# Query projection of a fused attention and expert kernel: x split and turned by DMA, half-precision parts, and two lower halves of p in one GpSimd instruction

## The chip, the cores and the metric

The kernel runs on one core of one Trainium2 chip. The metric is the device time in microseconds (us) of one execution; less is better. Three runs of the kernel before gave 261.17, 262.82 and 263.23 us, a median of 262.82 us. Engines are named as the profile names them: PE is TensorE, DVE VectorE, ACT ScalarE, POOL GpSimd, SP SyncE, whose queue (SPq) issues every DMA here.

## The reference

x and the context are 16 batches of 128 tokens by 1024, f32. H is 16 heads, the head width is 64 and L is 64.

```
xn   = (x - mean(x)) / sqrt(var(x) + 1e-5)
Cq   = xn @ Wq_d            # 1024 -> 128
Ckv  = ctx @ Wkv_d          # 1024 -> 64
g    = (Cq @ W_qk) per head # 128 -> 16 x 64
attn = softmax(g . Ckv / 8) # per head, 128 x 128 tokens
x    = x + attn @ (Ckv @ Wv_u per head)
y    = layernorm(x); route to one of 8 experts by the largest logit
x    = x + logit * (y @ A_e) @ B_e      # rank 16
```

The result must be close enough to f32 that the choice of the expert holds. So most products are made of half-precision parts: a value is split into a hi part (its f16 rounding) and a lo part (the rest, again f16), and three matmuls are accumulated, hi by hi, hi by lo and lo by hi.

## The kernel before

One batch b is one iteration. Batches overlap: in iteration i PE works at the keys, heads, maxima, scores and values of batch i-1, at the outputs (p by v) of batch i-2, at the experts of batch i-3 and i-4, and at the query of batch i. The order in which each engine takes its work is written out by hand in a function `iteration(i)` of each engine, and semaphores alone join the engines. Each engine, and SP's queue, takes its instructions strictly in that order, so a wait holds all that stands behind it.

What a batch passes through, with the names of tiles and lines:

- SP loads x and the context into rings of four (L228, L236), turns the context's hi and lo parts by DMA transpose (cT_hi L242, cT_lo L248) and stores results (L255).
- DVE takes statistics of x (L443, L445). POOL makes mean and 1/deviation of them (L307, L308, L310) and the normalised xn in f32 (`normal_x`, L347).
- PE turns xn with eight f32 transposes (L935, in two halves between `outputs` stages), ACT copies them from PSUM bank pair T to xT (L712, twice), and PE makes the query with eight f32 products, each recorded as two matmuls (`queries`, L957). ACT and DVE split it into q_hi (L718) and q_lo (L458).
- keys (L971 to L973), the key twice and turned (L724, L980, L731, L471), heads (L991 to L993), split into g_hi and g_lo (L737, L464).
- maxima (L1008) in two halves, each reduced by DVE (L489), turned by PE (L1017, `maxima_turned`), copied by ACT (nmaxT, L752). scores (L1041 to L1050) in two halves in the bank pair D, exp by ACT (prob, L758, four per batch), p_hi by ACT (L764, four) and p_lo by POOL (`p_low`, L378, four).
- values (L1026, L1027) go to the pair T and are split by ACT and DVE (v_hi L745, v_lo L479). outputs (L1077 to L1079) has stages 0 to 3, one for each quarter of p; DVE divides by the sums (`attention_output`, L522 to L529) and POOL adds x (`residual`, y_sb, L385).
- y is turned on PE in f32 (L1090) and split (L770, L451), then come the experts (L1106 to L1108), routing on DVE (L539 to L555) and the way out (L1129 to L1133, L571).

PSUM is scarce: xn's transposes, the heads, the values, y's transposes and the experts' output all go through the two banks of T, in turn. So `x_transposes`, `heads`, `values`, `y_transposes` and `experts_out` each wait until the user before has been split out of its bank. The bank M holds in turn the query, the key, the turned maxima and the last two heads' output.

The first iterations also prepare the weights once: hi and lo parts of Wkv, W_qk, the expert matrices (a_f turned in `expert_weights`, its mean taken in `expert_means`) and B (`output_weights`).

Of the kernel before, what the change touches and what calls it, by code (L numbers as in the profile page):

```python
# [20 lines left out]
def xattn_ffn_kernel(nc, x, ctx_in, w_q, w_qk, w_kv, w_v, route_w, a_w, b_w, out):  # L21
# [11 lines left out]
    C = E // P  # L33
# [12 lines left out]
    AS = 64.0  # L46
    SOFT = 1.0 / (WS * L ** 0.5)
# [4 lines left out]
    with ExitStack() as stack:  # L52
# [10 lines left out]
        wq = sb("wq", [P, C, LQ], f32)  # L63
# [8 lines left out]
        a_f = sb("a_f", [P, E], f32)  # L72
# [6 lines left out]
        b_f = sb("b_f", [P, NX, C, R], f32)  # L79
        b_p = sb("b_p", [P, C, NX, R], f32)  # L80
# [9 lines left out]
        xn = sb("xn", [P, 2, E], f32)  # L90
        xT = sb("xT", [P, C, P], f32)
# [31 lines left out]
        o_out = sb("o_out", [P, 2, E], f32)  # L123
        bn = sb("bn", [P, 2, 6], f32)
# [27 lines left out]
        x0_scale, x0_half = sem("x0_scale"), sem("x0_half")  # L152
        xT_mm2, xT_ready2 = sem("xT_mm2"), sem("xT_ready2")
# [54 lines left out]

        def y_bank(b):

            return D if b == NB - 1 else T
# [12 lines left out]
        def _(sp):  # L224
# [24 lines left out]

            def store(b):  # L250
# [12 lines left out]
            sp.dma_start(wq[:], w_q.rearrange("(c p) n -> p c n", p=P)).then_inc(wq_in, 16)  # L263
# [6 lines left out]
            sp.dma_start(a_f[:], a_w.rearrange("e r d -> (e r) d")).then_inc(a_in, 16)  # L270
            sp.dma_start(r_f[:], route_w).then_inc(a_in, 16)
            sp.dma_start(b_f[:], b_w.rearrange("e (p c) r -> p e c r", p=P)).then_inc(b_in, 16)
# [21 lines left out]
        def _(pool):  # L294
# [37 lines left out]
            nc.gpsimd.memset(mean[:], 1.0 / E).then_inc(consts, 1)  # L332
            for e in range(NX):
# [5 lines left out]
            def normal_x(b):  # L339
                if not live(b) or b == 0:  # L340
                    return
                if b == 1:
                    pool.wait_ge(x0_half, 1)
# [4 lines left out]
                                        ALU.add, ALU.mult).then_inc(xn_ready, 1)  # L348

# [30 lines left out]

            def residual(b, k):
# [11 lines left out]
            def output_weights():  # L393
                pool.wait_ge(b_in, 16)
                nc.gpsimd.tensor_scalar(b_p[:].rearrange("p c e r -> p e c r"), b_f[:], BS, 0.0,
# [6 lines left out]
            def iteration(i):  # L402
                scale_y(i - 5)
                residual(i - 4, 0)
                residual(i - 4, 1)
                p_low(i - 3, 0)
                p_low(i - 3, 1)
                if i == 3:
                    expert_weights_low()
                if i != 2:  # L410
                    normal_x(i - 1)
                p_low(i - 3, 2)
                p_low(i - 3, 3)
                if i == 2:
                    output_weights()
                if i == 1:
                    normal_x(1)
                if i == 3:
                    c_low(2)
                if i != 2:  # L420
                    c_low(i)
# [14 lines left out]
        def _(dve):  # L436
            def x_statistics(b):
                if live(b):
                    arrived(dve, x_in, b, RING)
                    wait(dve, x_stat, b)  # L440
                    wait(dve, xn_ready, b - 1)
# [12 lines left out]
            def q_low(b):  # L454
                if live(b):
                    dve.wait_ge(qhi_ready, b + 1)
                    wait(dve, g_mm2, 2 * b)
                    nc.vector.tensor_tensor(q_lo[:], M[:, 0:P], q_hi[:], ALU.subtract).then_inc(qlo_ready, 1)  # L458
# [135 lines left out]
            def centred_weights():  # L594
                dve.wait_ge(a_mid, 3)
                dve.wait_ge(m_mm, 1)
                dve.wait_ge(consts, 1 + 1 + 2 + NX + 3)
                nc.vector.tensor_tensor(ar[:, :, 0:HR], ar_raw[:], S[:, 0:HR].unsqueeze(1).broadcast_to([P, C, HR]),
                                        ALU.subtract).then_inc(a_ready, 1)

# [26 lines left out]
            def iteration(i):  # L627
                maximum(i - 2, 0)
                g_low(i - 2, 1)
                maximum(i - 2, 1)  # L630
                if i == 2:
                    value_weights()
                result(i - 5, 0)
# [4 lines left out]
                v_low(i - 2, 1)  # L638
                if i == 2:
                    centred_weights()  # L640
# [5 lines left out]
                y_turned_low(i - 3, 0)  # L646
                x_statistics(i)
# [3 lines left out]
                w_low(i - 4)  # L651
# [631 lines left out]
```

## Time and profile before

| | us |
|---|---|
| median of three runs | 262.82 |
| time of the profiled execution | 262.48 |
| its span in the trace | 260.6 |

| engine | busy us | share of the span |
|---|---|---|
| PE | 244.4 | 94% |
| DVE | 208.4 | 80% |
| ACT | 196.5 | 75% |
| POOL | 195.6 | 75% |

The busy share is the time in which an engine had an instruction under way. "Idle before" in a group of instructions is the time in which the engine had nothing under way just before them, and the arrow names what ended that. A duration is that of one instruction by itself; instructions of one engine overlap by some 0.1 us, so the distance between two starts can be less than a duration. The chain of waits is followed back from the last instruction and is cut into pieces of time that don't overlap; its pieces are what a stage costs on the path.

### The profile page before, as it was taken

To read this page: it belongs to the slowest core of one execution; us is meant where nothing else is said; L and a number is where in the kernel's file an instruction comes from. 1 tells how busy PE (TensorE), PEld (TensorE's weight loads), DVE (VectorE), ACT (ScalarE), POOL (GpSimd) and SP (SyncE) were. 2 spreads that over 40 slices of the span, in tenths; PEclk is the share of its full clock that TensorE was granted. 3 is DMA by queue.
4 is the path that set the end of the run, shared out by engine and by line. 5 is a ranking of instruction groups with operands and counts; after the bars stand their busy time and mean duration, and the time that the engine had idled before them with its cause. 6 is when DMAs were issued, how large, how long until landed. Compare 5 with 4: busy or idle time off the path is not lost.

```text
span 260.6 us, 9088 instructions
## 1 busy us (share of the span) xinstructions
PE 244.4 (94%) x3428; PEld 193.8 (74%) x3428; DVE 208.4 (80%) x415; ACT 196.5 (75%) x413; POOL 195.6 (75%) x231
## 2 busy tenths in 40 slices
PE   7868979999999999999999999999999999999873
PEld 7855857877787868788787878787877878775651
DVE  2394776788798888888897979888888979779984
ACT  1658768797897969696978879696969696886651
POOL 7348399988878788889888787888898888555152
PEclk9999999999999999999999999999999999999999
DMA  7999118944458655362744644553827340102005
GB/s 243 330 289 253 70 32 163 232 121 139 123 186 120 186 135 191 87 209 72 177 151 125 198 128 165 150 177 101 218 49 202 45 121 6 80 3 84 2 22 222
DMA packets 42363, 36.54 MB, mean 140 GB/s; under 512 B 33608, under 2 KB 35656, under 8 KB 42320
## 3 DMA queue, kind: packets, MB, share of 16 engines
q1 hardware_dynamic: 42320, 35.95, 50.4%
q8 instruction: 28, 0.46, 0.7%
q14 instruction: 15, 0.12, 0.2%
HBM read 19.69 MB, written 8.39 MB: 108 GB/s over the span
## 4 chain that ended last, share of the span: by engine, by line
PE 82%; DVE 6%; ACT 4%; POOL 3%; issue 3%; DVEq 0%; POOLq 0%; ACTq 0%
PE M L957 10%; PE T L1090 5%; PE T L935 5%; PE D L1041 4%; PE D L1008 3%; PE S L1106 3%; PE T L991 3%; PE T L1026 3%; PE S L1108 3%; PE S L1107 3%; PE O L1208 3%; PE D L1050 3%; PE T L993 2%; PE T L992 2%; PE D L1043 2%
## 5 line engine op out<-in xcount | busy, mean ns | idle before, releaser
L378 POOL TENSOR_TENSOR p_lo<-prob,p_hi 128x512 f16<-128x512 f32 x60 | 69.3, 1157 | 13.2 <-ACT p_hi L764 12.6
L489 DVE TENSOR_REDUCE nmax<-D 128x8 f32<-128x1024 f32 x32 | 39.1, 1223 | 2.4 <-PE D L1008 0.6
L385 POOL TENSOR_TENSOR y_sb<-x_sb,o_sb 128x512 f32<-128x512 f32 x30 | 37.9, 1284 | 2.5 <-DVE o_sb L529 2.3
L764 ACT ACTIVATE p_hi<-prob 128x512 f16<-128x512 f32 x64 | 39.7, 627 | 0.0
L758 ACT ACTIVATE prob<-D 128x512 f32<-128x512 f32 x64 | 37.7, 598 | 1.4 <-PE D L1050 1.4
L479 DVE TENSOR_TENSOR v_lo<-T,v_hi 128x512 f16<-128x512 f32 x32 | 22.0, 693 | 17.2 <-ACT v_hi L745 15.6
L957 PEld LDWEIGHTS M<-xT,wq 128*128 128x128 f32 x256 | 30.9, 192 | 3.0 <-issue 1.0
L957 PE MATMUL M<-xT,wq 128*128 128x128 f32 x256 | 31.2, 275 | 0.8 <-ACT xT L712 0.8
L371 POOL TENSOR_TENSOR c_lo<-c_sb,c_hi 128x1024 f16<-128x1024 f32 x15 | 32.0, 2137 | 0.0
L1077 PE MATMUL O<-v_hi,p_hi 128*128 128x65 f16 x224 | 27.2, 194 | 0.8 <-POOL p_lo L378 0.4
L1078 PE MATMUL O<-v_lo,p_hi 128*128 128x65 f16 x224 | 27.3, 193 | 0.0
L1079 PE MATMUL O<-v_hi,p_lo 128*128 128x65 f16 x224 | 27.0, 192 | 0.0
L464 DVE TENSOR_TENSOR g_lo<-T,g_hi 128x512 f16<-128x512 f32 x32 | 22.1, 691 | 3.3 <-ACT g_hi L737 1.2
L1077 PEld LDWEIGHTS O<-v_hi,p_hi 128*128 128x128 f16 x224 | 21.5, 98 | 3.1 <-DVE p_lo L496 0.8
L443 DVE BATCH_NORM_STATS2 bn<-x_sb 128x6 f32<-128x512 f32 x32 | 20.4, 680 | 4.2 <-DMA x_sb<-in_x_dram 4.2
L1106 PE MATMUL S<-ar_hi,yT_hi 128*128 128x137 f16 x120 | 23.3, 226 | 0.3 <-DVE yT_lo L451 0.3
L991 PE MATMUL T<-q_hi,wqk_hi 128*128 128x128 f16 x128 | 23.3, 220 | 0.3 <-DVE wqk_lo L617 0.3
L451 DVE TENSOR_TENSOR yT_lo<-T,yT_hi 128x512 f16<-128x512 f32 x30 | 20.6, 691 | 3.3 <-ACT yT_hi L770 1.8
L1108 PE MATMUL S<-ar_hi,yT_lo 128*128 128x137 f16 x120 | 23.2, 224 | 0.0
L1107 PE MATMUL S<-ar_lo,yT_hi 128*128 128x137 f16 x120 | 23.2, 223 | 0.0
L992 PE MATMUL T<-q_lo,wqk_hi 128*128 128x128 f16 x128 | 23.1, 219 | 0.0
L993 PE MATMUL T<-q_hi,wqk_lo 128*128 128x128 f16 x128 | 23.1, 219 | 0.0
(169 smaller groups left out, 800.2 us busy)
## 6 DMA issues: line engine op xcount, KB each, us to landing
x_sb<-in_x_dram SPq DMA_DIRECT2D x16, 512.0 KB, 3.5
c_sb<-in_ctx_dram SPq DMA_DIRECT2D x16, 512.0 KB, 4.6
out_dram<-o_out SPq DMA_DIRECT2D x15, 512.0 KB, 2.9
wq<-in_L_xattn_Wq_d_dram SPq DMA_DIRECT2D x1, 512.0 KB, 6.0
wqk_f<-in_L_xattn_W_qk_dram SPq DMA_DIRECT2D x1, 512.0 KB, 7.3
wv_f<-in_L_xattn_Wv_u_dram SPq DMA_DIRECT2D x2, 256.0 KB, 8.0
a_f<-in_L_ffn_A_dram SPq DMA_DIRECT2D x1, 512.0 KB
b_f<-in_L_ffn_Bw_dram SPq DMA_DIRECT2D x1, 512.0 KB, 10.4
```

Source lines behind the costliest of these rows:

```text
L371: nc.gpsimd.tensor_tensor(c_lo[:, b % 2, :], c_sb[:, b % RING, :], c_hi[:, b % 2, :], ALU.subtract).then_inc(clo_ready, 1)
L378: nc.gpsimd.tensor_tensor(p_lo[:, g, :], prob[:, g, :], p_hi[:, g, :], ALU.subtract).then_inc(plo_ready4, 1)
L385: nc.gpsimd.tensor_tensor(y_sb[:, b % RING, half(k)], x_sb[:, b % RING, half(k)], o_sb[:, b % 2, half(k)], ALU.add).then_inc(y_ready2, 1)
L489: nc.vector.tensor_reduce(nmax[:, :, G4 * j:G4 * j + G4], D[:].rearrange("p z (h t) -> p z h t", t=P), AX.X, ALU.max, negate=True).then_in ...
L758: nc.scalar.activation(prob[:, g, :], D[:, g % 2, :], ACT.Exp, scale=SOFT).then_inc(prob_ready4, 1)
L764: nc.scalar.activation(p_hi[:, g, :], prob[:, g, :], ACT.Copy).then_inc(phi_ready4, 1)
L957: last = nc.tensor.matmul(M[:, 0:P], wq[:, c, :], xT[:, c, :], start=(c == 0), stop=(c == C - 1))
L991: nc.tensor.matmul(g, w[0], q_hi[:], start=True, stop=False)
L1077: nc.tensor.matmul(o, hi, v_hi[:, b % 2, h, :], start=True, stop=False)
L1106: nc.tensor.matmul(s, yT_hi[:, c, :], ar_hi[:, c, :], start=(c == 0), stop=False)
L1107: nc.tensor.matmul(s, yT_hi[:, c, :], ar_lo[:, c, :], start=False, stop=False)
L1108: last = nc.tensor.matmul(s, yT_lo[:, c, :], ar_hi[:, c, :], start=False, stop=(c == C - 1))
```

## The change

For batches 0 and 1 the query is made as before. For batch 2 and later x isn't normalised before it is projected. ACT rounds x as it lies to x_hi (`x_high`, 128x1024), POOL takes the rest (`x_low`, 128x1024, two inputs), and two DMA transposes on SP's queue turn both. PE makes 24 f16 matmuls of wq_hi, wq_lo, xT_hi and xT_lo. The mean is taken out by the weights: a column's mean is subtracted from Wq once at the start (`query_means` on PE, `query_weights` on DVE, ACT and POOL). 1/deviation of each token is turned and spread over the partitions by one f32 PE transpose (`row_scale`), copied by ACT into r_bc, and multiplied into the query by DVE (`q_scaled`). POOL's small instructions on x's statistics go from three to two.

The third and fourth p_lo of a batch are one POOL instruction (`p_low_pair`, 128x1024). The order of the work on every engine is written anew. Several weight tiles now lie inside other tiles.

```diff
 # SP queue
+            def turn_x(b, parts, ready, turned, arrived):
+                if live(b) and b >= 2:
+                    sp.wait_ge(ready, b - 1)
+                    if b >= 4:
+                        sp.wait_ge(q_mm, b - 1)
+                    sp.dma_start_transpose(turned[:, b % 2, :, :], parts[:, b % 2, :]).then_inc(arrived[b % 2], 16)
...
+                if i != 3:
+                    turn_x_lo(i - 1)
                 turn_hi(i)
                 store(i - 5)
+                if i == 2:
+                    turn_x_hi(2)
+                    turn_x_lo(2)
                 turn_lo(i)
+                if i != 2:
+                    turn_x_hi(i)
 # POOL
+            def scale_x(b):
+                if live(b) and b >= 2:
+                    pool.wait_ge(x_stat, b + 1)
+                    wait(pool, r_mm, b - 2)
...
+                    nc.gpsimd.tensor_scalar(part[:, 1:2], stat[:, 1:2], 1.0, EPS, ALU.mult, ALU.add).then_inc(x_ln, 1)
...
+                    nc.gpsimd.tensor_tensor(part[:, 2:3], part[:, 1:2], powers[:, 0:1], ALU.pow).then_inc(r_ready, 1)
+            def x_low(b):
...
+                    nc.gpsimd.tensor_tensor(x_lo[:, b % 2, :], x_sb[:, b % RING, :], x_hi[:, b % 2, :],
+                                            ALU.subtract).then_inc(xlo_ready, 1)
+            def query_weights():
+                pool.wait_ge(wqhi_ready, 1)
+                nc.gpsimd.tensor_tensor(wq_lo[:], wq_c, wq_hi[:], ALU.subtract).then_inc(wqlo_ready, 1)
+            def p_low_pair(b, g):
+                if live(b) and b < NB - 1:
+                    pool.wait_ge(phi_ready4, 4 * b + g + 2)
...
+                    nc.gpsimd.tensor_tensor(p_lo[:, g:g + 2, :], prob[:, g:g + 2, :], p_hi[:, g:g + 2, :],
+                                            ALU.subtract).then_inc(plo_ready4, 2)
...
                 residual(i - 4, 1)
+                if i == 4:
+                    c_low(3)
                 p_low(i - 3, 0)
                 p_low(i - 3, 1)
+                x_low(i - 1)
                 if i == 3:
+                    query_weights()
                     expert_weights_low()
-                if i != 2:
-                    normal_x(i - 1)
-                p_low(i - 3, 2)
-                p_low(i - 3, 3)
+                scale_x(i - 1)
+                p_low_pair(i - 3, 2)
 # DVE
+            def q_scaled(b):
+                if live(b) and b >= 2:
+                    dve.wait_ge(q_mm, b + 1)
+                    dve.wait_ge(rbc_ready, b - 1)
+                    nc.vector.tensor_tensor(q_bank(b), M[:, 0:P], r_bc[:], ALU.mult).then_inc(qs_ready, 1)
...
                 maximum(i - 2, 0)
+                k_low(i - 2)
                 g_low(i - 2, 1)
...
                 v_low(i - 2, 0)
-                v_low(i - 2, 1)
...
                 routed(i - 4)
+                q_scaled(i - 1)
                 q_low(i - 1)
+                if i != 2:
+                    v_low(i - 2, 1)
...
                 g_low(i - 1, 0)
-                k_low(i - 1)
 # ACT
                 y_variance(i - 5)
+                row_scale(i - 2)
...
+                if i > 3:
+                    x_high(i - 1)
                     exp_full(i - 3, 0)
                     v_high(i - 3, 0)
+                    v_high(i - 3, 1)
                     exp_full(i - 3, 1)
                     exp_high(i - 3, 0)
-                    v_high(i - 3, 1)
...
+                    x_high(2)
+                    query_weights()
                     output_weights()
                     expert_weights_high()
                 q_high(i - 2)
...
                 k_high(i - 2)
+                exp_high(i - 3, 2)
+                if i > 3:
+                    exp_high(i - 3, 3)
+                g_high(i - 2, 1)
                 if i > 2:
                     c_high(i)
 # PE
+            def queries_of_parts(b):
...
+                    pe.wait_ge(xThi_in[b % 2], 16 * (b // 2))
+                    pe.wait_ge(xTlo_in[b % 2], 16 * (b // 2))
+                    pe.wait_ge(om_ready, b - 1)
+                    for c in range(C):
+                        nc.tensor.matmul(M[:, 0:P], wq_hi[:, c, :], xT_hi[:, b % 2, c, :], start=(c == 0), stop=False)
+                        nc.tensor.matmul(M[:, 0:P], wq_hi[:, c, :], xT_lo[:, b % 2, c, :], start=False, stop=False)
+                        last = nc.tensor.matmul(M[:, 0:P], wq_lo[:, c, :], xT_hi[:, b % 2, c, :], start=False,
+                                                stop=(c == C - 1))
+            def row_scale(b):
+                if live(b) and b >= 2:
+                    pe.wait_ge(r_ready, b - 1)
+                    freed(0, (out_ready2, b - 4), (glo_ready2, b - 1))
+                    nc.tensor.transpose(T[:, 0, 0:P], ln[:, 0, 2:3].broadcast_to([P, P]), ident[:]).then_inc(r_mm, 1)
...
                 heads(i - 1, 0)
-                outputs(i - 2, 0)
                 keys_turned(i - 1)
...
                 experts(i - 3, 0)
+                outputs(i - 2, 0)
                 maxima(i - 1, 0)
...
+                maxima_turned(i - 1)
                 outputs(i - 2, 2)
-                maxima_turned(i - 1)
...
                     outputs(i - 2, 3, slice(0, 2))
-                    x_transposes(i, 0)
                     outputs(i - 2, 3, slice(2, 4))
-                    x_transposes(i, 1)
...
+                    row_scale(i)
                     scores(i - 1, 0)
                     values(i - 1, 0)
                     values(i - 1, 1)
...
-                queries(i)
+                if i < 2:
+                    queries(i)
+                else:
+                    queries_of_parts(i)
                 y_transposes(i - 2, 0)
                 scores(i - 1, 1)
```

## Rows read from the trace of the kernel before

**Rows 1.** The page: engine, busy us (share of the span), instructions.

```profile
PE 244.4 (94%) x3428; PEld 193.8 (74%) x3428; DVE 208.4 (80%) x415; ACT 196.5 (75%) x413; POOL 195.6 (75%) x231
```

**Rows 2.** Busy us of each engine in one period of the steady stretch.

```profile
core 0: us, PE busy (x) PEld busy (x) DVE busy (x) ACT busy (x) POOL busy (x), PEclk, DMA share, GB/s
119.61:133.89 14.28, 14.28 (x216) 11.38 (x213) 12.35 (x26) 11.78 (x25) 12.03 (x14) 1.00 0.58 150
```

**Rows 3.** The chain of waits in that period: start us, us, what.

```profile
122.69 0.03 PE O L1077
...
122.78 0.14 PE M L1017
...
123.11 0.49 PE T L935 x4
...
126.22 1.78 PE M L957 x16
...
130.85 0.06 PE T L991
...
131.46 0.06 PE T L993
```

**Rows 4.** Groups by line: busy us, mean ns, idle before.

```profile
L371 POOL TENSOR_TENSOR c_lo<-c_sb,c_hi 128x1024 f16<-128x1024 f32 x15 | 32.0, 2137 | 0.0
...
L347 POOL TENSOR_SCALAR xn<-x_sb,ln 128x1024 f32<-128x1024 f32 x15 | 17.9, 1194 | 1.6
...
L712 ACT ACTIVATE xT<-T 128x512 f32<-128x512 f32 x32 | 17.3, 591 | 1.2 <-PE T L935 1.1
...
L701 ACT ACTIVATE c_hi<-c_sb 128x1024 f16<-128x1024 f32 x15 | 15.7, 1050 | 0.0
...
L752 ACT ACTIVATE nmaxT<-M 128x128 f16<-128x128 f32 x16 | 4.4, 277 | 15.2 <-PE M L1017 15.2
...
L526 DVE TENSOR_TENSOR o_sb<-M,rsum 128x128 f32<-128x128 f32 x16 | 4.7, 291 | 0.5
...
L479 DVE TENSOR_TENSOR v_lo<-T,v_hi 128x512 f16<-128x512 f32 x32 | 22.0, 693 | 17.2 <-ACT v_hi L745 15.6
```

**Rows 5.** POOL in order of time through the period: start us, us, idle before.

```profile
119.61 2.36 POOL L378 TENSOR_TENSOR p_lo<-prob,p_hi 128x512 f16<-128x512 f32 x2 [0.23 <-ACT p_hi L764]
...
124.52 0.19 POOL L357 TENSOR_SCALAR ln<-ysq 128x1 f32<-128x1 f32 x1 [0.46 <-ACT squares L782]
...
125.53 2.52 POOL L385 TENSOR_TENSOR y_sb<-x_sb,o_sb 128x512 f32<-128x512 f32 x2 [0.19 <-DVE o_sb L529]
...
129.67 1.16 POOL L378 TENSOR_TENSOR p_lo<-prob,p_hi 128x512 f16<-128x512 f32 x1 [0.50 <-ACT p_hi L764]
131.39 0.19 POOL L307 TENSOR_SCALAR ln<-mv 128x1 f32<-128x1 f32 x1 [0.56 <-issue]
```

**Rows 6.** ACT in order of time after the turned maxima of a period.

```profile
137.24 0.28 ACT L752 ACTIVATE nmaxT<-M 128x128 f16<-128x128 f32 x1 [0.98 <-PE M L1017]
...
139.54 0.60 ACT L758 ACTIVATE prob<-D 128x512 f32<-128x512 f32 x1
140.09 0.60 ACT L745 ACTIVATE v_hi<-T 128x512 f16<-128x512 f32 x1
```

**Rows 7.** DMA transposes: median us to landing; the DMA share while one runs alone.

```profile
cT_hi<-c_hi SPq DMA_TRANSPOSE x15, 3.1
cT_lo<-c_lo SPq DMA_TRANSPOSE x15, 3.9
...
134.30:136.30 2.00, 2.00 (x25) 1.25 (x24) 1.79 (x3) 0.89 (x3) 1.95 (x3) 1.00 0.68 131
```

**Rows 8.** ACT in order of time: the opening, and nmaxT of batches 2 and 15.

```profile
34.81 0.63 ACT L764 ACTIVATE p_hi<-prob 128x512 f16<-128x512 f32 x1
...
51.20 0.28 ACT L752 ACTIVATE nmaxT<-M 128x128 f16<-128x128 f32 x1 [0.68 <-PE M L1017]
...
237.03 0.28 ACT L752 ACTIVATE nmaxT<-M 128x128 f16<-128x128 f32 x1 [0.98 <-PE M L1017]
```

More of the change, by code:

```diff
@@ L46, in xattn_ffn_kernel @@
     AS = 64.0
+    QS = 32.0
     SOFT = 1.0 / (WS * L ** 0.5)
@@ L123, in xattn_ffn_kernel @@
         o_out = sb("o_out", [P, 2, E], f32)
+        x_hi = sb("x_hi", [P, 2, E], f16)
+        x_lo = sb("x_lo", [P, 2, E], f16)
+        xT_hi = sb("xT_hi", [P, 2, C, P], f16)
+        xT_lo = sb("xT_lo", [P, 2, C, P], f16)
+        wq_hi = sb("wq_hi", [P, C, LQ], f16)
+        wq_lo = sb("wq_lo", [P, C, LQ], f16)
+        mean_q = sb("mean_q", [P, P], f32)
+        r_bc = sb("r_bc", [P, P], f32)
+        wq = y_sb[:, 0, :].rearrange("p (c n) -> p c n", n=LQ)
+        wq_c = y_sb[:, 1, :].rearrange("p (c n) -> p c n", n=LQ)
+        xT = y_sb[:, 2, :].rearrange("p (c t) -> p c t", t=P)
+        b_f = y_sb[:, 3, :].rearrange("p (e c r) -> p e c r", e=NX, r=R)
+        b_p = o_sb[:, 0, :].rearrange("p (c e r) -> p c e r", c=C, r=R)
+        a_f = o_sb[:, 1, :]
+        xn = o_out
         bn = sb("bn", [P, 2, 6], f32)
@@ L248, in turn_lo, with turn_x_hi, turn_x_lo @@
                     sp.dma_start_transpose(cT_lo[:, b % 2, :, :], c_lo[:, b % 2, :]).then_inc(cTlo_in[b % 2], 16)
+            def turn_x(b, parts, ready, turned, arrived):
[4 more added lines that the diff above has]
+                    sp.dma_start_transpose(turned[:, b % 2, :, :], parts[:, b % 2, :]).then_inc(arrived[b % 2], 16)
+            def turn_x_hi(b):
+                turn_x(b, x_hi, xhi_ready, xT_hi, xThi_in)
+            def turn_x_lo(b):
+                turn_x(b, x_lo, xlo_ready, xT_lo, xTlo_in)
             def store(b):
@@ L440, in x_statistics @@
                     wait(dve, x_stat, b)
-                    wait(dve, xn_ready, b - 1)
+                    wait(dve, xn_ready, min(b - 1, 2))
+                    wait(dve, r_ready, b - 3)
                     for k in range(2):
@@ L958, in queries, with query_means, row_scale @@
                     last.then_inc(q_mm, 1)
+            def queries_of_parts(b):
+                if live(b):
+                    if b == 2:
+                        pe.wait_ge(wqlo_ready, 1)
+                    pe.wait_ge(xThi_in[b % 2], 16 * (b // 2))
[6 more added lines that the diff above has]
+                                                stop=(c == C - 1))
+                    last.then_inc(q_mm, 1)
+            def query_means():
+                pe.wait_ge(consts, 1 + 1 + 2 + NX + 4)
+                for c in range(C):
+                    last = nc.tensor.matmul(S[:, 2 * P:3 * P], mean_q[:], wq[:, c, :], start=(c == 0), stop=(c == C - 1))
+                last.then_inc(wq_mm, 1)
+            def row_scale(b):
+                if live(b) and b >= 2:
+                    pe.wait_ge(r_ready, b - 1)
+                    freed(0, (out_ready2, b - 4), (glo_ready2, b - 1))
+                    nc.tensor.transpose(T[:, 0, 0:P], ln[:, 0, 2:3].broadcast_to([P, P]), ident[:]).then_inc(r_mm, 1)
             def keys(b):
```

118 lines of the change are left out of this document (76 added, 42 removed).

## The prediction

> **What bounds it now.** I read the page's busy shares first: PE has by far the largest [rows 1]. A share is an average, so I then took one period of the steady stretch, from one pair of p_lo on POOL to the next. It lasts 14.28 us; PE is busy in all of it, DVE for 12.35, POOL for 12.03 and ACT for 11.78 us [rows 2]. The chain of waits in that period is made of PE pieces alone, one behind the other [rows 3]. So PE's own work sets the period, and work taken off PE is worth its full time until another engine or a handover comes due. From nmaxT of batch 2 (51.20) to that of batch 15 (237.03) there are 13 periods of 14.29 us [rows 8]. These 13 are where the change acts evenly; what lies ahead of them is told apart, and the 23.6 us behind them hold no query.
>
> **PE, removed.** Eight f32 transposes, in two pieces of four of which one is 0.49 us: 0.98. Eight f32 products in one piece: 1.78. Together 2.76 us a period [rows 3].
>
> **PE, added.** 24 f16 matmuls of 128 columns. In the heads, twelve start from 130.85 to 131.46, eleven steps, 0.0555 us each [rows 3]; 24 cost 1.33. One f32 transpose (`row_scale`), like L1017, 0.14 [rows 3]. PE's floor is 14.28 - 2.76 + 1.33 + 0.14 = 12.99. A first matmul of another kind can cost 0.1 more, so I take 13.1.
>
> **ACT.** Out go two xT of 591 ns, in come x_hi, taken as c_hi, its form, 1.05, and r_bc, taken as nmaxT, 0.28 [rows 4]: 11.78 - 1.18 + 1.33 = 11.9 us. **DVE** gets `q_scaled`, taken as L526, which also multiplies 128x128 out of PSUM, 0.29 [rows 4]: 12.6 us. Both stay under the floor.
>
> **POOL.** This is the engine to watch. In the period it waits 0.23, 0.46, 0.19, 0.50 and 0.56 us, 1.94 in all [rows 5], so its work with the gaps between instructions is 12.34. Out go xn, 1.19 [rows 4], and one small instruction, 0.19 [rows 5]. In comes x_lo, two inputs and 128x1024 like c_lo: 2.14 [rows 4]. The pair of p_lo is of c_lo's form too, 2.14, where the two of now take 2.36 [rows 4, 5]; 0.22 saved. Sum 12.34 - 1.19 - 0.19 + 2.14 - 0.22 = 12.88 us, only 0.2 under PE. The price of the pair is bounded by 2.14 below and 2.36 above; I take 2.14, the row of the same form. The two-input instruction takes 1.79 times the one-input one of equal size [rows 4].
> The Trainium skill (GPSIMD Engine Reference, Performance versus the Vector engine) gives about 2.6 cycles an element for a two-input tensor_tensor against about 1.8 for a tight loop, and puts it at the read port. An estimate from that figure is 2.2 us for 1024 elements; with it at c_lo, x_lo and the pair, the POOL sum would be 13.1 us, level with PE. The trace speaks for 2.14.
>
> **Handovers.** PE's order is fixed, so I followed one period from the start of nmaxT. Now the first exp starts 2.30 later and v_hi 0.55 after that [rows 6]. On ACT, xT (starts about 1.0 us apart from the exp) gives way to r_bc and x_hi, 0.2 + 0.95 in distances of starts: v_hi starts at about 3.0, is done at 3.6, v_lo (0.69 [rows 4]) at 4.3. `y_transposes` of the next half needs that bank. PE reached the query 3.44 us after L1017 [rows 3]; in the new order `outputs` 2 (12 pieces of 0.03, 0.37) lies behind L1017 too, the transposes don't, so the new query begins at 3.44 + 0.37 - 0.98 + 0.14 = 2.97 and ends at 4.30, or 4.1 counted from nmaxT. PE thus waits about 0.2 us. The two v_hi in a row also push exp 1 to about 4.5 to 5; scores 1 are due at 4.3 + 0.44 and just about find it. DVE's x statistics and g_lo end within 0.2 us of when the next maxima are ready. I charge 0.25 for all this: period 13.35 us, gain 0.94 a period. The bounds are 13.1 (no wait at all) and 13.7 (below).
>
> **DMA.** Two more transposes a period. One alone held the 16 DMA engines for 0.68 of 2.00 us, 1.36 us [rows 7]; the share goes from 0.58 x 14.28 = 8.3 us to 11.0 of 13.35, or 0.82. They land in 3.1 to 3.9 us [rows 7]. x_lo is ready some 9.7 us after nmaxT (POOL: y_sb from 2.9 [rows 5], then two p_lo and x_lo), and its transpose is due at 13.35 + 2.8 = 16.1, so 6.5 us are left for 3.9. x_hi is early by a period. On SP's queue `turn_x_lo` stands ahead of `turn_hi`, whose c_hi comes 2 us later, and `turn_x_hi` ahead of the next load of x, whose y_sb comes later still; neither holds a transfer that was ready. Cost: nothing, covered by those 6.5 us; if they are used up, PE waits for the excess each period.
>
> **The opening.** Once, weights of Wq are prepared: 8 f32 matmuls on PE (as L957, 1.8 us, mostly where it waits for the first maxima), 128x1024 on DVE (about 1.3), wq_hi on ACT (1.05), wq_lo on POOL (2.14). ACT and PE come some 0.5 us late to batch 1. The critical one is POOL: its instructions in order from the last p_hi of batch 0, which now stands behind c_hi (34.81 [rows 8] + 0.95 + the rounding of p_hi, about 35.9 with the rest), are pair 2.14, c_lo 2.14, a wait 0.5, y_sb 2.52, c_lo 2.14, two p_lo 2.32, x_lo 2.14, small ones 0.9, pair 2.14: it ends at 52.8. That pair is wanted by `outputs` 2 just after the turned maxima, whose nmaxT was at 51.20 [rows 8]. So the 13 periods begin about 1.6 us late. Bounds: nothing, if POOL catches up, and 3.
>
> **Sum.** 260.6 + 1.6 - 13 x 0.94 = 250.0 of span. The profiled execution took 262.48, 1.9 over its span, and the median of the runs, 262.82, is 0.3 above that: 250.0 + 2.2 = 252 us.
>
> **Rivals.**
> A, the forecast: period 13.35, bounds 13.1 and 13.55; with an opening between 0 and 3 that is 248 to 255. Chance 0.52.
> B, DVE takes over as the pacemaker. It has 12.6 us of work, and its waits for v_hi [rows 4], for the last outputs and now for q_hi lie between q_scaled and q_lo. With 1.1 us of waits, about what it has now in v_lo and rsum, the period is 13.7: 260.6 + 1.6 - 13 x 0.59 + 2.2 = 256.7. For it: q_low waits for ACT behind q_scaled, and the maxima of the next batch wait for DVE. Against: distances between DVE's starts are less than the durations, so 12.6 is an upper figure. Chance 0.25.
> C, transposes come late. From a landing of about 7.5 us, twice the row of cT_lo, the excess of 1 us brings the period back to 14.3: 260.6 + 1.6 + 2.2 = 264. Against: the DMA share is 0.58 [rows 2] and SP's queue is mostly idle. Chance 0.08.
> D, slower: POOL becomes the bound and keeps its waits. Its 12.88 us of work plus the 1.94 it waits now make 14.82, and 13 x 0.53 + 1.6 more: 260.6 + 8.5 + 2.2 = 271 us. It decides from 1.4 us of waits on. For it: `residual` waits for DVE and `scale_y` for ACT as before, and the pair waits for the later p_hi. Against: x_lo is put where POOL waited 0.56 for the statistics and takes a value that ACT made long before, and p_hi 2 and 3 now stand one behind the other on ACT. Chance 0.08.
> E, better than PE's floor with the opening: below 248, since each f32 transpose among f16 matmuls also slows its neighbours. Chance 0.07.
>
> **Range and chances.** 248 to 260 takes in A, B and the room up to C, some 0.82. About 1% is what a measurement can tell from no change: 260.2 to 265.4. Faster 0.84 (A, B, E), same 0.09 (C and the edge of B), slower 0.07 (D).
>
> **What would show it.** The profile after should have PE busy nearly throughout the steady stretch, with nmaxT of batch 2 at 52 to 53 and then every 13.35 us; L1090 waiting some 0.2 us for v_lo; the 24 query matmuls in 1.3 to 1.4 us; POOL busy over 12.5 us a period with under 0.6 of waits; no PE wait for a transpose of x. If p_lo releases PE's outputs each period, D is at work; if PE's maxima wait for DVE's nmax, B. The forecast is wrong if the period is 13.7 or more, or if PE's pieces for the query sum to over 1.6 us.

## The result, and the profile after

The changed kernel takes 253.47 us, the median of four runs (252.69 to 254.18), against 262.26 for the kernel before beside it (four runs, 261.17 to 263.23). The ratio is 0.9653, with a 95% interval of 0.9621 to 0.9684: 3.5% faster. The forecast was 252, and 248 to 260. The profiled execution took 254.18 us with a span of 252.4; its forecast was a span of 250.0. So 2.4 us of span are to be explained, and this section shows where they sit.

The page of the changed kernel: the engines' busy time as in [rows 1], the granted clock in 40 slices, and the shares of the chain that ended last.

```profile
PE 233.9 (93%) x3458; PEld 178.9 (71%) x3458; DVE 209.4 (83%) x430; ACT 194.9 (77%) x414; POOL 205.5 (81%) x204
...
PEclk9999995999999999999999999999999999999999
...
PE 76%; ACT 9%; DVE 8%; issue 4%; POOL 1%; DVEq 0%; ACTq 0%; POOLq 0%
```

PE has 10.5 us less work than in [rows 1] and is still the busiest; POOL has 9.9 us more. One slice has the clock at 0.5; that one was not foreseen.

The steady stretch first. nmaxT of batch 2 and of batch 15, in ACT's order of time (start, us, idle before), answer to [rows 8]:

```profile
53.97 0.28 ACT L858 ACTIVATE nmaxT<-M 128x128 f16<-128x128 f32 x1 [0.69 <-PE M L1152]
...
228.86 0.28 ACT L858 ACTIVATE nmaxT<-M 128x128 f16<-128x128 f32 x1 [0.99 <-PE M L1152]
```

Thirteen periods lie between them, 174.89 us, so one is 13.45 where it was 14.29. Behind the last come 23.5 us, as before. The 13 periods gained 10.9 us; the stretch ahead of batch 2 lost 2.8 (53.97 against 51.20).

One such period, in the columns of [rows 2]:

```profile
134.68:148.13 13.45, 13.27 (x216) 10.13 (x213) 12.35 (x27) 11.52 (x26) 12.60 (x12) 1.00 0.88 198
```

PE is no longer busy in all of it. The chain of waits through a period (start, us, what) shows the one place where it stands, in the form of [rows 3]:

```profile
123.86 0.23 PE T L1167
124.12 0.61 ACT v_hi L851
124.76 0.70 DVE v_lo L555
125.46 0.14 issue
125.59 0.63 PE T L1230 x4
```

L1166 and L1167 make the values in the two banks of T, ACT and DVE split them out, and only when the first bank is split may PE put the transposes of y (L1230) there. The chain names the last L1167 ahead of v_hi, but v_hi of the first bank does not need that one. ACT had no idle time before it; it came when ACT's order let it, behind x_hi and the first exp:

```profile
122.69 1.05 ACT L805 ACTIVATE x_hi<-x_sb 128x1024 f16<-128x1024 f32 x1
123.64 0.59 ACT L864 ACTIVATE prob<-D 128x512 f32<-128x512 f32 x1
124.12 1.09 ACT L851 ACTIVATE v_hi<-T 128x512 f16<-128x512 f32 x2
```

The query's 24 matmuls run beside ACT and DVE. They start at 123.91; the last starts at 125.20 and makes way 0.06 later. From 125.26 to 125.59 PE stands: 0.33 us a period. 13.45 - 0.33 = 13.12 is what PE's own work takes. (The 13.27 of the row above also counts the time in which the last query matmul runs out.)

POOL in order of time through the same period, in the form of [rows 5]:

```profile
122.79 0.19 POOL L417 TENSOR_SCALAR ln<-ysq 128x1 f32<-128x1 f32 x1 [0.48 <-ACT squares L888]
123.07 0.55 POOL L424 TENSOR_TENSOR ln<-ln,powers 128x1 f32<-128x1 f32 x1
123.75 2.53 POOL L452 TENSOR_TENSOR y_sb<-x_sb,o_sb 128x512 f32<-128x512 f32 x2
126.29 2.28 POOL L438 TENSOR_TENSOR p_lo<-prob,p_hi 128x512 f16<-128x512 f32 x2
128.53 2.15 POOL L403 TENSOR_TENSOR x_lo<-x_sb,x_hi 128x1024 f16<-128x1024 f32 x1
```

Of its five waits of before, 1.94 us, one is left, 0.48. The groups by line, in the form of [rows 4], give the prices that had to be taken from neighbours:

```profile
L445 POOL TENSOR_TENSOR p_lo<-prob,p_hi 128x1024 f16<-128x1024 f32 x15 | 31.9, 2130 | 4.7 <-issue 2.5 <-ACT p_hi L870 2.3
L438 POOL TENSOR_TENSOR p_lo<-prob,p_hi 128x512 f16<-128x512 f32 x30 | 34.2, 1163 | 1.0 <-ACT p_hi L870 0.9
...
L403 POOL TENSOR_TENSOR x_lo<-x_sb,x_hi 128x1024 f16<-128x1024 f32 x14 | 30.0, 2145 | 1.3 <-ACT x_hi L805 1.3
```

x_lo takes 2.145 us and the pair 2.130, both as c_lo did [rows 4]. The Trainium skill (GPSIMD Engine Reference, Performance versus the Vector engine) gives about 2.6 cycles an element, from which the estimate was 2.2 us; the trace is 2 to 3% under it.

The opening. POOL around batch 0's pair and the next residual, then batch 1's pair:

```profile
36.48 2.12 POOL L445 TENSOR_TENSOR p_lo<-prob,p_hi 128x1024 f16<-128x1024 f32 x1 [2.26 <-ACT p_hi L870]
38.55 2.13 POOL L431 TENSOR_TENSOR c_lo<-c_sb,c_hi 128x1024 f16<-128x1024 f32 x1
41.91 2.50 POOL L452 TENSOR_TENSOR y_sb<-x_sb,o_sb 128x512 f32<-128x512 f32 x2 [1.23 <-DVE o_sb L605]
...
51.72 2.13 POOL L445 TENSOR_TENSOR p_lo<-prob,p_hi 128x1024 f16<-128x1024 f32 x1
```

The first pair waits 2.26 us for the fourth p_hi. Behind it POOL has one long gap, the 1.23 us ahead of y_sb, up to the end of batch 1's pair at 53.85, and nmaxT of batch 2 is at 53.97. PE, meanwhile, in order of time (two matmuls behind waits, then two of 512 columns):

```profile
36.78 0.33 PE L1152 MATMUL M<-ident,nmax 128*128 128x128 f32 x1 [1.37 <-DVE nmax L565]
38.66 0.24 PE L1217 MATMUL O<-v_hi,p_hi 128*128 128x65 f16 x1 [1.55 <-POOL p_lo L445]
...
40.76 0.64 PE L1183 MATMUL D<-g_lo,k_hi 64*128 64x512 f16 x2
```

The same two matmuls of L1183 take 0.38 us at 122.29. From 37 to 38 us the granted clock is 0.53 on average, and from there to 43.9 it is at the lower of its two levels, 1.2 GHz instead of 2.4; in busy time by stretches (columns of [rows 2]; the clock is the third figure from the end):

```profile
37.00:38.00 1.00, 0.11 (x1) 0.00 (x0) 0.00 (x0) 0.28 (x1) 1.00 (x1) 0.53 0.06 16
...
39.00:40.00 1.00, 1.00 (x23) 1.00 (x20) 0.00 (x0) 0.00 (x0) 1.00 (x1) 0.50 0.00 0
...
44.00:45.00 1.00, 1.00 (x22) 1.00 (x20) 0.58 (x1) 0.93 (x2) 1.00 (x2) 1.00 0.88 307
```

Ahead of the fall PE had stood 0.41 us until 35.02 and 1.37 until 36.78. An average of 0.53 over 37 to 38 us means 0.06 us at the higher level and the rest at half of it, so the clock fell at about 37.06. That is while L1152 was still under way (36.78 to 37.11), and before the wait of 1.55 us began. The Trainium skill (TensorE: Matmul & The Clock Gate, What's actually happening) says that a monitor sets the clock by how busy PE has been recently; a fall behind two waits agrees.

### The profile page after: what moved, and what is told of

The parts are those of the page before. It is cut to its first block, busy times and chain, and to the rows that moved or that the text cites. A ratio compares the mean times of both kernels' runs of the same rounds, so it can differ in the third digit from the quotient of the medians.

```text
span 252.4 us, 9197 instructions
## 1 busy us (share of the span) xinstructions
PE 233.9 (93%) x3458; PEld 178.9 (71%) x3458; DVE 209.4 (83%) x430; ACT 194.9 (77%) x414; POOL 205.5 (81%) x204
## 4 chain that ended last, share of the span: by engine, by line
PE 76%; ACT 9%; DVE 8%; issue 4%; POOL 1%; DVEq 0%; ACTq 0%; POOLq 0%
PE T L1230 6%; PE D L1143 4%; PE D L1181 4%; PE T L1166 3%; PE S L1246 3%; PE T L1126 3%; DVE v_lo L555 3%; ACT v_hi L851 3%; PE T L1167 3%; PE S L1248 3%; PE S L1247 3%; PE D L1190 3%; PE O L1356 3%; PE D L1183 3%; PE O L1217 3%
## 5 line engine op out<-in xcount | busy, mean ns | idle before, releaser
L452 POOL TENSOR_TENSOR y_sb<-x_sb,o_sb 128x512 f32<-128x512 f32 x30 | 37.9, 1288 | 2.9 <-DVE o_sb L605 1.2
L445 POOL TENSOR_TENSOR p_lo<-prob,p_hi 128x1024 f16<-128x1024 f32 x15 | 31.9, 2130 | 4.7 <-issue 2.5
L438 POOL TENSOR_TENSOR p_lo<-prob,p_hi 128x512 f16<-128x512 f32 x30 | 34.2, 1163 | 1.0 <-ACT p_hi L870 0.9
L403 POOL TENSOR_TENSOR x_lo<-x_sb,x_hi 128x1024 f16<-128x1024 f32 x14 | 30.0, 2145 | 1.3 <-ACT x_hi L805 1.3
L1217 PE MATMUL O<-v_hi,p_hi 128*128 128x65 f16 x224 | 26.2, 196 | 2.0 <-POOL p_lo L445 1.5
L1218 PE MATMUL O<-v_lo,p_hi 128*128 128x65 f16 x224 | 26.3, 194 | 0.0
L1219 PE MATMUL O<-v_hi,p_lo 128*128 128x65 f16 x224 | 26.1, 194 | 0.0
L843 ACT ACTIVATE g_hi<-T 128x512 f16<-128x512 f32 x32 | 19.2, 601 | 8.8 <-PE T L1128 8.8
L1217 PEld LDWEIGHTS O<-v_hi,p_hi 128*128 128x128 f16 x224 | 21.2, 98 | 3.0 <-POOL p_lo L445 1.9
```

The costliest lines, as they stand in the source:

```text
L438: nc.gpsimd.tensor_tensor(p_lo[:, g, :], prob[:, g, :], p_hi[:, g, :], ALU.subtract).then_inc(plo_ready4, 1)
L445: nc.gpsimd.tensor_tensor(p_lo[:, g:g + 2, :], prob[:, g:g + 2, :], p_hi[:, g:g + 2, :], ALU.subtract).then_inc(plo_ready4, 2)
L452: nc.gpsimd.tensor_tensor(y_sb[:, b % RING, half(k)], x_sb[:, b % RING, half(k)], o_sb[:, b % 2, half(k)], ALU.add).then_inc(y_ready2, 1)
L1217: nc.tensor.matmul(o, hi, v_hi[:, b % 2, h, :], start=True, stop=False)
```

## The experiments

The reading to be tested: PE's own work, 13.1 us, sets the period; one handover (values out of bank T) adds 0.33; the opening adds 2.8, through POOL's pair and the clock. The rivals: that the lighter query alone would have given the gain, without the new order; that the pair of p_lo carries part of it; that the two added transposes cost something.

### Less work on PE in the old order

From batch 2 on this kernel leaves out four of the eight chunks of the query's product.

```diff
-                    for c in range(C):
-                        last = nc.tensor.matmul(M[:, 0:P], wq[:, c, :], xT[:, c, :], start=(c == 0), stop=(c == C - 1))
+                    cs = C if b < 2 else HC
+                    for c in range(cs):
+                        last = nc.tensor.matmul(M[:, 0:P], wq[:, c, :], xT[:, c, :], start=(c == 0), stop=(c == cs - 1))
```

> Left out: from batch 2 on the query's product takes four of its eight chunks, in the kernel before. Theory: PE's own work sets the period of the kernel before, so 0.89 us less of PE work (half of the 1.78 us piece) shortens each of 13 periods from 14.29 to about 13.4 us, and the opening period too: 250 to 251 us, ratio 0.953 to 0.958. Rival: another engine stands close behind PE and takes part of the gain: ratio 0.97 or above, and the trace shows PE waiting for that engine.

It took 258.73 us (257.4 to 258.84) against 261.93: ratio 0.9854, 0.9805 to 0.9904. My theory missed, the rival held. nmaxT stands at 93.60 and 107.58: a period of 13.98, so of 0.89 us taken off PE 0.31 came back. The chain of waits of this kernel (start, us, what), 4.3 us behind nmaxT:

```profile
97.93 0.61 ACT v_hi L745
98.54 0.02 issue
98.57 0.06 DVE v_lo L479
...
98.85 0.33 issue
99.17 0.35 DVE wh L555
99.53 0.04 issue
99.57 0.33 PE S L1118
```

In the kernel before this chain was PE pieces alone [rows 3], and this run shows what stood right behind PE: v_hi, v_lo and wh on ACT and DVE. A chain that is all PE says who is last, not by how much. In the changed kernel wh stands in the chain no longer, and 0.84 us a period is gained: its order puts the two v_hi one behind the other, and `outputs` 2 fills PE behind the turned maxima. In this trial the old order gave 0.31 of 0.89 us, about a third. What the whole new query would have given in it, with ACT's and POOL's work changed too, no run shows, nor which move of the new order is worth what.

### The pair of p_lo alone, in the old order

```diff
-                p_low(i - 3, 2)
-                p_low(i - 3, 3)
+                p_low_pair(i - 3, 2)
```

> The kernel before with the third and fourth p_lo in one GpSimd instruction, nothing else. Theory: POOL waits 1.94 us a period there, so 0.2 us less work on it is worth nothing: the same time within 0.4%. Rival 1: the third p_lo now comes about 1 us later and PE's outputs wait for it, 0.1 to 0.3 us a period, 1 to 4 us in all. Rival 2: a gain of 0.2 us a period, 2.6 us, were POOL on the path.

275.49 us (273.28 to 276.76), ratio 1.0502 (1.0437 to 1.0566): 5% slower where I expected nothing. The first rival named this wait, at 0.1 to 0.3 us a period. The period is 15.05, 0.76 more than before. ACT and then POOL, in order of time:

```profile
122.62 0.62 ACT L770 ACTIVATE p_hi<-prob 128x512 f16<-128x512 f32 x1
123.33 0.60 ACT L743 ACTIVATE g_hi<-T 128x512 f16<-128x512 f32 x1
123.83 0.62 ACT L770 ACTIVATE p_hi<-prob 128x512 f16<-128x512 f32 x1
```

```profile
124.58 2.13 POOL L385 TENSOR_TENSOR p_lo<-prob,p_hi 128x1024 f16<-128x1024 f32 x1 [1.49 <-issue]
```

The third p_hi was done at 123.24. A single p_lo could have begun there and ended at about 124.4; the pair begins at 124.58, behind the fourth p_hi, and hands both halves over at 126.71. The waits of this kernel from 60 to 220 us (total, times, longest) name who pays:

```profile
PEld O L1083 <- POOL p_lo L385: 12.0, 11, 1.1
...
PE O L1083 <- POOL p_lo L385: 6.4, 10, 0.6
```

One instruction in place of two saves 0.2 us on POOL and makes the earlier half wait for the later one. That was the mechanism of rival D, with the right place, in the order where it applies.

### The pair in the old order, with the two p_hi made next to each other

```diff
                 exp_high(i - 3, 2)
+                exp_high(i - 3, 3)
                 g_high(i - 2, 1)
...
-                exp_high(i - 3, 3)
```

> The kernel before with the pair in one GpSimd instruction, and on ACT the third and fourth p_hi one behind the other, ahead of the second g_hi. Theory: the pair alone cost 0.77 us a period because it must wait for the fourth p_hi, which stood 1.2 us behind the third on ACT; with that order mended the pair starts about 0.65 us sooner and most of the loss goes: period 14.3 to 14.6 us instead of 15.05, the whole 262.5 to 267 us. Rival: the larger instruction is slow for POOL's neighbours or for DVE by itself: the period stays near 15 us.

265.37 us (264.18 to 267.18) against 262.51: ratio 1.012 (1.007 to 1.017), period 14.42. POOL now has:

```profile
107.64 2.13 POOL L385 TENSOR_TENSOR p_lo<-prob,p_hi 128x1024 f16<-128x1024 f32 x1 [0.80 <-issue]
```

Of the 0.76 us that the pair cost a period, 0.63 went with the distance between the two p_hi. The other 0.13 is not traced. The changed kernel makes them adjacent, and the next run shows that the pair does no harm in its steady stretch.

### The changed kernel with four single p_lo

```diff
-                p_low_pair(i - 3, 2)
+                p_low(i - 3, 2)
+                p_low(i - 3, 3)
```

> The changed kernel with the third and fourth p_lo as two instructions again. Theory: POOL has 0.46 us of waits a period, so 0.2 us more work on it costs nothing and the steady period stays at 13.45 us; in the opening, where PE waits for the pair, the third p_lo is ready 1 us sooner for one wait at most: the whole within 1 us of the changed kernel, 252.5 to 254. Rival: POOL is so near the path that 0.2 us a period shows as 2 to 3 us more.

252.43 us (252.27 to 253.1), ratio 0.9624 (0.959 to 0.9659). The steady period, in the columns of [rows 2]:

```profile
134.00:147.45 13.45, 13.27 (x212) 10.13 (x210) 12.35 (x27) 11.52 (x26) 12.70 (x13) 1.00 0.94 198
```

The same 13.45, with 0.1 us more on POOL. The pair is worth nothing in the steady stretch. In the opening it costs: nmaxT of batch 3 is at 65.72 here and at 67.42 in the changed kernel. Part of this is the clock, whose mean is 0.992 in this profiled execution and 0.986 in that one. The median is 1.0 us lower, but the two intervals of the ratio overlap, and against the two runs of the changed kernel with a mean clock of 0.992 and 0.993 (252.69 and 253.09) it is 0.3 to 0.7 lower. So the whole difference is less sure than its place.

### The handover: x_hi out of the way of v_hi

ACT makes x_hi right ahead of the first exp and v_hi. Here it is made at the end of the iteration before, when ACT waits anyway (0.64 us ahead of ymean).

```diff
                 if i > 3:
-                    x_high(i - 1)
                     exp_full(i - 3, 0)
...
                 if i == 3:
                     exp_high(0, 3)
+                if i > 2:
+                    x_high(i)
...
+                        act.wait_ge(xlo_ready, b - 3)
```

> The changed kernel with x_hi of batch 3 and later taken off the place between r_bc and the first exp and made at the end of ACT's iteration before, where ACT idles some 1.3 us. Theory: the wait of 0.3 to 0.4 us a period of y's transposes for v_lo is owed to ACT's order, as v_hi stands behind x_hi: the period falls from 13.45 to 13.05 to 13.15 us, 4 to 5 us less in all, about 249 us, ratio to the kernel before 0.947. Rival: POOL, with 12.9 us of work, or DVE becomes the bound at once and the period stays above 13.35 us: no more than 1 us gained.

252.01 us (251.65 to 252.71), ratio 0.9618 (0.958 to 0.9656). The period is 13.13 (nmaxT at 94.79 and 107.92), as expected, and PE's wait for v_lo is gone from the waits. The whole gave 1.5 us in the median, where 4 to 5 were expected. The profiled executions tell where it went. From nmaxT of batch 3 to that of batch 15 it takes 3.5 us less than in the changed kernel (157.95 against 161.44), but batch 3 comes 1.1 later (68.52 against 67.42), so the span is 2.4 less (250.0 against 252.4). ACT in order of time has the loss:

```profile
54.38 1.06 ACT L806 ACTIVATE x_hi<-x_sb 128x1024 f16<-128x1024 f32 x1 [1.34 <-DMA x_sb<-in_x_dram]
...
55.40 0.27 ACT L859 ACTIVATE nmaxT<-M 128x128 f16<-128x128 f32 x1
```

x_hi is now asked for a period sooner, before x of batch 4 has landed, and it stands ahead of nmaxT on ACT's queue: 55.40 instead of 53.97. The step was right in the stretch and wrong in the opening.

### The opening: single p_lo for batch 0, its last p_hi ahead of c_hi

```diff
-                p_low_pair(i - 3, 2)
+                if i == 3:
+                    p_low(0, 2)
+                    p_low(0, 3)
+                else:
+                    p_low_pair(i - 3, 2)
...
-                if i > 3:
+                if i >= 3:
                     exp_high(i - 3, 3)
...
-                if i == 3:
-                    exp_high(0, 3)
```

> The changed kernel with the opening alone altered: for batch 0 the third and fourth p_lo are two instructions and ACT makes the fourth p_hi ahead of c_hi of batch 3. Theory: in the opening PE waits 1.55 us for the pair, and TensorE's granted clock then stands at 0.50 from about 37.5 to 43.5 us; both go: nmaxT of batch 2 comes at 51.5 to 52.3 instead of 53.97 and the whole time falls by 1.7 to 2.5 us. Rival: the opening is bound by POOL's own sum of work, so that only the wait of POOL for p_hi counts and batch 2 gains under 0.5 us. Periods after it stay at 13.45 us in either.

251.96 us (251.4 to 252.42), ratio 0.9612 (0.9574 to 0.9651), 1.5 under the changed kernel where 1.7 to 2.5 were expected. POOL starts at once, and PE keeps the full clock in the profiled execution:

```profile
33.63 2.27 POOL L438 TENSOR_TENSOR p_lo<-prob,p_hi 128x512 f16<-128x512 f32 x2
35.86 2.13 POOL L431 TENSOR_TENSOR c_lo<-c_sb,c_hi 128x1024 f16<-128x1024 f32 x1
39.13 2.54 POOL L452 TENSOR_TENSOR y_sb<-x_sb,o_sb 128x512 f32<-128x512 f32 x2 [1.14 <-DVE o_sb L609]
```

```profile
51.13 0.20 PE L1219 MATMUL O<-v_hi,p_hi 128*128 128x65 f16 x1 [1.69 <-POOL p_lo L445]
```

nmaxT of batch 2 comes at 49.48, 4.5 us sooner than in the changed kernel and sooner than the expected 51.5 to 52.3. Then PE waits 1.69 us for batch 1's pair, which is the rival's part: POOL's sum of work holds what follows. By batch 3 (64.63 against 67.42) 2.8 are left, and the span is 2.8 shorter. Batch 1's pair ends at 51.07 here and at 53.85 there: the same 2.8. So in the opening it is POOL's chain from the last p_hi of batch 0 to the pair of batch 1 that sets the time, as the forecast had it.

### Keeping PE busy while it waits

The changed kernel with eleven transposes whose result nobody reads, behind the turned maxima of batch 1:

```diff
                 maxima_turned(i - 1)
+                if i == 2:
+                    pe.wait_ge(a_ready, 1)
+                    for n in range(11):
+                        nc.tensor.transpose(S[:, 0:P], ident[:], ident[:])
                 outputs(i - 2, 2)
```

> The changed kernel with eleven unused f32 transposes of the unit matrix on PE, once, where PE waits in the opening for the pair of p_lo; their result is read by nobody. Theory: they keep the granted clock of TensorE at its higher level; the matmuls from 38.6 to 43.4 us then run at 2.4 instead of 1.2 GHz, and half of those 4.8 us comes back, less what POOL's own chain holds: nmaxT of batch 2 at 52 to 53 instead of 53.97, the whole 0.8 to 2 us less. Rival: POOL holds the opening alone, the clock costs nothing: batch 2 within 0.3 us of now although the clock shows 1.00.

256.04 us (255.73 to 257.62), ratio 0.9768 (0.9728 to 0.9808): 2.6 us more than the changed kernel, where 0.8 to 2 less was expected. A miss. Busy time and clock by stretches:

```profile
37.00:38.00 1.00, 0.80 (x7) 0.81 (x8) 0.14 (x1) 0.28 (x1) 1.00 (x1) 0.95 0.00 0
38.00:39.00 1.00, 1.00 (x7) 0.98 (x5) 0.00 (x0) 0.00 (x0) 1.00 (x2) 0.50 0.00 0
...
56.00:57.00 1.00, 1.00 (x6) 0.31 (x4) 1.00 (x2) 1.00 (x2) 0.83 (x3) 0.50 1.09 242
```

The clock fell at 37.9 although PE was busy from 37.2 on, and a second time at about 55, after PE had waited 1.46 us for batch 1's pair until 54.47. So the last of the three waits is not needed for the first fall, as the changed kernel, whose clock fell ahead of it, shows too. nmaxT of batch 2 came at 53.04, 0.9 sooner than in the changed kernel, but that of batch 3 at 69.25, 1.8 later. Of the 1.8, 0.4 lie ahead of the transposes (c_hi on ACT at 35.18 against 34.77), 0.15 on POOL up to the end of batch 1's pair (54.41 against 53.85, 0.56 later in all), and 1.3 behind it, where the clock was at its lower level: nmaxT of batch 3 lies 14.8 behind the end of the pair instead of 13.6.

### One more DMA transpose a batch

```diff
                 if i != 2:
                     turn_x_hi(i)
+                turn_spare(i)
```

`turn_spare` turns the high weights of W_qk, 128x1024 f16, into a tile that nothing reads.

> The changed kernel with one more DMA transpose of 128x1024 f16 a batch, of constant data into a tile that nobody reads, behind that of x_hi on SP's queue. Theory: transposes of x have 6 us to spare, so the DMA share rises by 0.1 to near 1.0 but the time stays within 0.5% of the changed kernel, 253 to 254.5. Rival: the queue is so full that loads of x or the transposes of the context come late: over 1% slower, and PE or ACT waits for a transfer in the trace.

254.95 us (254.22 to 256.11), ratio 0.9718 (0.9678 to 0.9759), by the ratios 0.7% above the changed kernel, a little over the expected half per cent; the two intervals overlap. A steady period and PE in the opening:

```profile
134.68:148.13 13.45, 13.27 (x214) 10.14 (x212) 12.35 (x27) 11.52 (x25) 12.57 (x12) 1.00 1.06 209
```

```profile
58.30 0.22 PE L1091 MATMUL M<-xT_hi,wq_hi 128*128 128x128 f16 x1 [1.56 <-issue]
```

The DMA share goes to 1.06 as this view counts it, and the period stays 13.45. Only once, in the opening, does a query come late. SP's queue issues that batch's transpose of x_lo at 52.54 instead of 51.41, behind the first spare one and the loads of x and the context, and this landed 5.7 us later, the longest of its kind, where 4.4 is the median. Rival C is out with room to spare in the stretch; in the opening the room is less than one transpose.

### Both corrections joined

x_hi late from batch 5 on, single p_lo for batches 0 and 1, the last p_hi of batch 0 early.

```diff
-                p_low_pair(i - 3, 2)
+                if i in (3, 4):
+                    p_low(i - 3, 2)
+                    p_low(i - 3, 3)
+                else:
+                    p_low_pair(i - 3, 2)
...
                 if i > 3:
-                    x_high(i - 1)
+                    if i < 6:
+                        x_high(i - 1)
                     exp_full(i - 3, 0)
...
-                if i > 3:
+                if i >= 3:
                     exp_high(i - 3, 3)
...
-                if i == 3:
-                    exp_high(0, 3)
+                if i > 4:
+                    x_high(i)
```

> The changed kernel with three edits of order joined: x_hi of batch 5 and later at the end of ACT's iteration before, the third and fourth p_lo of batches 0 and 1 as two instructions, the fourth p_hi of batch 0 ahead of c_hi of batch 3. Theory: the gains add, since the one is of the steady stretch and the others of the opening: period 13.13 us from batch 5 on and batch 3 some 3 to 4 us sooner than in the changed kernel: 247 to 248.5 us, ratio to the kernel before 0.943 to 0.949. Rival: the opening's wait has only been moved and POOL's sum of work takes the gain: 250 us or more.

248.58 us (247.85 to 249.15), ratio 0.947 (0.9435 to 0.9505). The steady period:

```profile
134.00:147.10 13.10, 13.10 (x211) 10.11 (x210) 12.31 (x27) 11.65 (x27) 12.52 (x11) 1.00 0.90 203
```

PE is busy in all of it again, and nmaxT at 92.10 and 105.23 gives a period of 13.13. That is PE's floor as forecast, and neither DVE with 12.31 us of work nor POOL with 12.52 comes in its way. This kernel is 1.9% under the changed one, and its median lies just over the expected 247 to 248.5. What is missing is in the opening: batch 3 has nmaxT at 65.84, 1.6 sooner than in the changed kernel, where 3 to 4 were expected. The same kernel, run again:

> The joined kernel unchanged, beside the one with the ten transposes: 248.6 us within 0.4%, period 13.13 us.

248.29 us (247.87 to 249.57), ratio 0.9469 (0.9441 to 0.9496): the same. The first profiled execution had the lower clock from about 38.3 to 41.7 us, this one did not. nmaxT of batch 2 is at 49.39 instead of 52.11, but that of batch 3 at 65.26 instead of 65.84: most of what the clock takes in the opening hides behind POOL.

### The joined kernel with PE kept busy ahead of the turned maxima

```diff
+                if i == 2:
+                    pe.wait_ge(a_ready, 1)
+                    for n in range(10):
+                        nc.tensor.transpose(S[:, 0:P], ident[:], ident[:])
                 maxima_turned(i - 1)
                 outputs(i - 2, 2)
```

> The joined kernel with ten unused f32 transposes of the unit matrix on PE, once, ahead of the turned maxima of batch 1, where PE waits 1.37 us for DVE. Theory: the clock stays at its higher level in the opening (in the joined kernel it stands at 0.50 from about 38.4 to 41.6 us), the 3.2 us at half clock give back up to 1.6 us, less what POOL holds: 0.5 to 1.5 us less than the joined kernel run beside it. Rival: as when the transposes stood behind the turned maxima, the clock falls all the same and nothing or a loss comes of it.

249.08 us (248.19 to 249.52), ratio 0.9488 (0.9461 to 0.9514). No gain; the rival was right. Four of the six runs still have a mean granted clock of 0.992 or 0.993, and those take 249.02 to 249.52, against 248.19 and 248.39 at 1.00. Without the transposes it was one of six beside it and two of four in the run before. So nothing shows that they keep the clock up.

## Why the prediction held, and where it missed

**What bounds it.** Right. Work taken off PE came back, and PE's floor of 12.99 to 13.1 measured 13.12, and 13.13 in the joined kernel. The 24 query matmuls take 1.35 us (forecast 1.33), `row_scale` 0.14. But the first paragraph of the forecast says that work taken off PE is worth its full time until another engine or a handover comes due, and it did not ask how near that was. In the old order, by the trial with half a query, it was 0.31 us away.

**Handovers.** The right place, `y_transposes` behind v_lo, and too small a price: 0.33 instead of 0.2, in a charge of 0.25. v_lo ended 4.22 us behind nmaxT (forecast 4.3), the query 4.03 (4.1). What was left out is the 0.14 us from the end of v_lo to the first transpose, the "issue" piece of the chain. This is 0.08 of the 0.1 by which the period is over the forecast, 13.45 for 13.35; the rest is the floor. Over 13 periods it makes 1.3 us.

**ACT, DVE, POOL.** ACT has 11.52 us of work (11.9), DVE 12.35 (12.6, called an upper figure). POOL has 12.97 with the gaps between instructions, 13.45 less its wait of 0.48 (12.88). Rival B is false: from 60 to 220 us the only wait of PE's matmuls is the one for v_lo, which hangs on ACT. The weight loads of the maxima (L1143) and of the turned maxima (L1152) do wait up to 0.4 us each for DVE's nmax, but beside matmuls that are under way; for the maxima it was so in the kernel before too. Rival D is false in this order: no p_lo holds the steady outputs. The pair alone in the old order showed that it was not idle. Rival E, a gain beyond PE's floor, did not come either. The first matmul behind f32 transposes does take 0.1 more in the chain than the next (L1181 0.32, L1183 0.22), but so does the first of the values behind f16 work (L1166 0.32, L1167 0.22).

**DMA.** Hidden in the steady stretch, as forecast, with a share of 0.88 where 0.82 was worked out. A transpose more was hidden there too. Rival C is false.

**The opening.** The term that was mis-sized most: 2.8 us instead of 1.6. The path was the right one, POOL's from the last p_hi of batch 0 to the pair of batch 1. nmaxT of batch 3 lies 13.57 us behind the end of that pair in the changed kernel and 13.56 in the one with the opening mended. The pair was forecast to end at 52.8 and ended at 53.85. POOL's first pair began at 36.48 instead of 35.9; this is a slip of addition, as the forecast's own terms, 34.81 + 0.95 and 0.63 for the rounding, make 36.4. `residual` waited 1.23 us for o_sb instead of the 0.5 taken from the steady stretch. Of that wait about 0.5 is the lower clock: from the first outputs of L1217 to the start of y_sb it is 3.25 us in the changed kernel and 2.72 in the one with the opening mended, where the clock stayed. The other pieces of POOL's sum came out 0.3 shorter together than added up. The forecast had no term for the clock at all, though it put new waits of PE into the opening.

That nmaxT of batch 2, the mark that the forecast used, shows this delay is luck. In the new order the turned maxima stand ahead of `outputs` 2 and do not wait for the pair. With the clock up they came at 49.48, and PE then stood 1.69 us. In the changed kernel's profiled execution PE, at the lower clock, came level with POOL: 53.97 and 53.85.

**The sum.** 1.3 for the period and 1.2 for the opening are 2.5; the span is 2.4 over the forecast. The median is 1.5 over it, since the profiled execution was the slowest of the four. Both misses lie on one side, and neither is the price of an instruction: those were right within 0.1 us wherever a row of the same form stood. What was missing is the step between two engines, half a microsecond of addition and half of the clock. By the forecast's own terms the bounds of A are 247.3 and 256.2, not 248 and 255; the result lies inside both.

**What stays open.** Why the clock falls in some executions and not in others of the same kernel. In the run with eleven transposes PE was busy where it had stood 1.55 us, and the clock fell all the same, 0.7 us after PE had work again; in the changed kernel it fell before that wait. Which of the earlier waits matter, and what would keep it up, was not found. How much of the new order's worth belongs to which move was not tried.

## What to carry to other kernels

When the chain of waits is one engine alone, ask which handover stands next behind it and how far; taking out half of the disputed work, as a trial, answers that for one run. Joining two instructions ties the first result to the last input: look at when each input is ready before counting the saving. A handover through two other engines costs their work and the step from the last one's end to the next start, 0.14 us here, each period; work that nobody waits for belongs on the other side of it.

## What the runs showed of the hardware

One spell at the lower clock costs about 1 us in these kernels, less than the 3.2 us that one slice of the page, 6.3 us at half clock, suggests. Executions of the same kernel with a mean granted clock of 1.00 and of 0.990 to 0.993 differ so: 251.4 and 251.63 against 252.29 and 252.42 with the opening mended, 247.85 and 248.05 against 249.12 and 249.15 joined. At the lower level a matmul of 512 columns takes 0.64 us for 0.38, and matmuls of 65 columns start 0.055 us apart where 0.03 is usual. All four runs of the changed kernel had the clock fall, two with a mean of 0.986 (253.85 and 254.18) and two with 0.992 and 0.993 (252.69 and 253.09): this is most of the spread between its runs. None had the clock up throughout, so what the fall costs the changed kernel itself is not measured.
